# Half of the GRU's gates computed in the first stage and loaded by the node update

### What does this kernel compute?

```python
def L0(h, edge_indices, edge_attr, W1, b1, W2, b2, W_ih, b_ih, W_hh, b_hh):
    row, col = edge_indices[0], edge_indices[1]
    edge_in = concatenate([h[row], h[col], edge_attr], axis=-1)
    msg = relu(edge_in @ W1.T + b1) @ W2.T + b2
    agg = segment_sum(msg, row, num_segments=3125)
    gx = agg @ W_ih.T + b_ih
    gh = h @ W_hh.T + b_hh
    xr, xz, xn = split(gx, 3, axis=-1)
    hr, hz, hn = split(gh, 3, axis=-1)
    r, z = sigmoid(xr + hr), sigmoid(xz + hz)
    n = tanh(xn + r * hn)
    return (1.0 - z) * n + z * h

h = maximum(layernorm(x), 0.0)          # x: 3125 nodes x 256
x = x + L0(h, ...)                      # 50000 edges
h = maximum(layernorm(x), 0.0)
x = x + L1(h, ...)                      # three layers of attention over the edges
```

### What does the change do?

The half of the gates that depends on `h` alone, `h @ W_hh.T` with both biases (768 columns: r and z with `b_ih + b_hh`, and the n part with `b_hh`), is computed in the first stage as a further piece, `gates0`, at pieces 2 and 5; the edge product moves to pieces 1 and 4. ScalarE copies the gates from their banks and stores them as `h0_gates`, where it stored the transpose of `h`. The node update loads those rows in place of the transpose, TensorE computes only the half that depends on the sums, and VectorE adds the loaded half. The two additions of biases in the update go.

```diff
-        h0Td = dram("h0T", (NPAD, HID))
+        h0gd = dram("h0_gates", (NPAD, 3 * HID))
...
+            sp.dma_start(gate_rows, a["b_gate"]).then_inc(pr["weights"], 16)
...
-            for v, w in ((brz, a["b_ih"][0:512]), (brzh, a["b_hh"][0:512]), (bxn, a["b_ih"][512:768]),
-                         (bhn, a["b_hh"][512:768])):
-                sp.dma_start(v, row_of(w)).then_inc(node_loads, 16)
+            sp.dma_start(bxn, row_of(a["b_in3"])).then_inc(node_loads, 16)
...
-                    need_sp(n1["gate_psum"], i, i * 2, s - 1)
-                    sp.dma_start(ghTf[s], rows(h0Td, b)).then_inc(n1_hT[s], 16)
+                    need_sp(n1["n_pre"], i, i * 2, s - 1)
+                    sp.dma_start(ghg[s], rows(h0gd, b)).then_inc(n1_hT[s], 16)
...
-                    need(act_, n0["pq_psum"], i, i * 2, s - 1)
-                    need(act_, n0_hT[s], i, 0, i * 16)
+                    need(act_, n0["gate_psum"], i, i * 2, s - 1)
                     hold(act_)
                     sc_.activation(hTf[s], banks[s][:, 0:256], ACT.Copy).then_inc(n0["hT"], 1)
-                    act_.wait_ge(n0["hT"], i * 2 + (s + 1))
-                    act_.dma_start(rows(h0Td, b), hTf[s]).then_inc(n0_hT[s], 16)
...
+                    act_.wait_ge(n0["gate_psum"], i * 2 + (s + 1))
+                    need(act_, n0_hT[s], i, 0, i * 16)
+                    hold(act_)
+                    sc_.activation(hgate[s][:, 0:512], banks[2 + s][:, :], ACT.Copy)
+                    sc_.activation(hgate[s][:, 512:768], banks[s][:, 256:512], ACT.Copy).then_inc(n0["gates"], 1)
+                    act_.wait_ge(n0["gates"], i * 2 + (s + 1))
+                    act_.dma_start(rows(h0gd, b), hgate[s]).then_inc(n0_hT[s], 16)
...
-            v.wait_ge(node_loads, 64)
-            v.tensor_tensor(brz, brz, brzh, ALU.add).then_inc(n1["vstep"], 1)
-            v.wait_ge(n1["vstep"], 1)
+            v.wait_ge(node_loads, 16)
...
                     v.wait_ge(n1["gate_psum"], b + 1)
+                    v.wait_ge(n1_hT[s], i * 16 + 16)
                     hold(v)
-                    v.tensor_tensor(rz[s], banks[2 + s][:, :], brz, ALU.add).then_inc(n1["rz_pre"], 1)
-                    st(v.tensor_tensor(gt, banks[4 + s][:, 256:512], bhn, ALU.add))
+                    v.tensor_tensor(rz[s], banks[2 + s][:, :], ghg[s][:, 0:512], ALU.add).then_inc(n1["rz_pre"], 1)
                     v.wait_ge(n1["rz"], b + 1)
-                    st(v.tensor_tensor(gt, gt, rz[s][:, 0:256], ALU.mult))
+                    hold(v)
+                    st(v.tensor_tensor(gt, ghg[s][:, 512:768], rz[s][:, 0:256], ALU.mult))
...
             def rows0(i, s):
                 pe.wait_ge(n0["hT"], i * 2 + (s + 1))
                 if not isinstance(i, int):
-                    pe.wait_ge(n0["pq"], (i * 2 + (s - 1)) * 5)
+                    pe.wait_ge(n0["gates"], i * 2 + (s - 1))
...
+            def gates0(i, s):
+                pe.wait_ge(n0["pq"], (i * 2 + (s + 1)) * 5)
+                hold(pe)
+                for out_, cs in ((banks[2 + s][:, :], slice(0, 512)), (banks[s][:, 256:512], slice(512, 768))):
+                    for k in range(2):
+                        mm(out_, hT[s][:, k, :], wgate[:, 2 + k, cs], start=k == 0, stop=False)
+                    t = mm(out_, ones[0:2, :], gate_rows[:, cs], start=False, stop=True)
+                t.then_inc(n0["gate_psum"], 1)
+
             def node_piece(i, at_):
-                if at_ in (0, 3):
-                    turned0(i, at_ // 3)
-                elif at_ in (2, 5):
-                    rows0(i, at_ // 3)
+                if at_ < 6:
+                    (turned0, rows0, gates0)[at_ % 3](i, at_ // 3)
...
                 pe.wait_ge(n1["aggT"], b + 1)
-                pe.wait_ge(n1_hT[s], (b // 2) * 16 + 16)
                 if b > 1:
                     pe.wait_ge(n1["n_pre"], b - 1)
-                for j, (src, w) in enumerate(((aggT[s], 0), (aggT[s], 1), (ghT[s], 2), (ghT[s], 3))):
-                    mm(banks[2 + s][:, :], src[:, j % 2, :], wgate[:, w, 0:512], start=j == 0, stop=False)
+                for j in range(2):
+                    mm(banks[2 + s][:, :], aggT[s][:, j, :], wgate[:, j, 0:512], start=j == 0, stop=False)
                 mm(banks[2 + s][:, :], cts[s][0:1, :], fb[:, 0:512], start=False, stop=True)
-                for part in range(2):
-                    src = (aggT, ghT)[part][s]
-                    for j in range(2):
-                        t = mm(banks[4 + s][:, 256 * part:256 * (part + 1)], src[:, j, :],
-                               wgate[:, 2 * part + j, 512:768], start=j == 0, stop=j == 1 and part == 1)
-                    if part == 0:
-                        mm(banks[4 + s][:, 0:256], cts[s][0:1, :], fb[:, 512:768], start=False, stop=True)
+                for j in range(2):
+                    mm(banks[4 + s][:, 0:256], aggT[s][:, j, :], wgate[:, j, 512:768], start=j == 0, stop=False)
+                t = mm(banks[4 + s][:, 0:256], cts[s][0:1, :], fb[:, 512:768], start=False, stop=True)
                 t.then_inc(n1["gate_psum"], 1)
```

More of the change, by code:

```diff
@@ L285, in gnn @@
         acc1u = at(work, 0, NWIN * HEADS, WIN)
-        ghT = [at(node, 256 * s, 2, P) for s in range(2)]
-        ghTf = [node[:, 256 * s:256 * s + 256] for s in range(2)]
+        hgate = [ring[:, 3 * HID * s:3 * HID * (s + 1)] for s in range(2)]
+        gate_rows = ring[0:2, 2640:2640 + 3 * HID]
+        ghg = [ring[:, 256 + 3 * HID * s:256 + 3 * HID * (s + 1)] for s in range(2)]
         gh = [node[:, 512 + 256 * s:768 + 256 * s] for s in range(2)]
@@ L298, in gnn @@
         cts = [accr[0:4, 4096 + P * s:4096 + P * (s + 1)] for s in range(2)]
-        brz, brzh = ring[:, 0:512], ring[:, 512:1024]
-        bxn, bhn = ring[:, 1024:1280], ring[:, 1280:1536]
+        bxn = ring[:, 0:256]
         iw = at(ring, 0, 2, HID)
@@ L338, in gnn @@
         pr_attr, pr_scat = sems("pr_attr", 2), sems("pr_scat", 2)
-        n0 = events("n0", "h hT_psum hT pq_psum pq")
+        n0 = events("n0", "h hT_psum hT pq_psum pq gate_psum gates")
         n0_x, n0_h, n0_hT, n0_q = (sems(f"n0_{w}", 2) for w in ("x", "hst", "hTst", "qst"))
@@ L456, in _ @@
                 load_attr(m)
-            after(pr["weights"], 144)
+            after(pr["weights"], 160)
             barrier(sp, B_PREP)
@@ L523, in _ @@
             pairs(sp, load_gate)
-            after(node_loads, 64)
+            after(node_loads, 16)
             barrier(sp, B_N1)
@@ L844, in nodes0 @@
                     act_.dma_start(rows(qrows, b), qst[s]).then_inc(n0_q[s], 16)
+                    act_.wait_ge(n0["gate_psum"], i * 2 + (s + 1))
[5 more added lines that the diff above has]
+                    act_.dma_start(rows(h0gd, b), hgate[s]).then_inc(n0_hT[s], 16)
+            act_.wait_ge(pr["blank"], 16 * ITERS)
             pairs(act_, nodes0)
@@ L951, in _ @@
             entry_turned(1)
-            act_.wait_ge(node_loads, 96)
+            act_.wait_ge(node_loads, 48)
             entry_hidden(0)
@@ L1037, in _ @@
             opening(LAYERS - 1)
-            act_.wait_ge(node_loads, 160)
+            act_.wait_ge(node_loads, 112)
             def hidden_relu(b):
@@ L1245, in update0 @@
                     b = i * 2 + s
-                    st = Steps(v, n1["vstep"], b, 7, 1)
+                    st = Steps(v, n1["vstep"], b, 6)
                     v.wait_ge(n1["gate_psum"], b + 1)
+                    v.wait_ge(n1_hT[s], i * 16 + 16)
                     hold(v)
-                    v.tensor_tensor(rz[s], banks[2 + s][:, :], brz, ALU.add).then_inc(n1["rz_pre"], 1)
-                    st(v.tensor_tensor(gt, banks[4 + s][:, 256:512], bhn, ALU.add))
+                    v.tensor_tensor(rz[s], banks[2 + s][:, :], ghg[s][:, 0:512], ALU.add).then_inc(n1["rz_pre"], 1)
                     v.wait_ge(n1["rz"], b + 1)
-                    st(v.tensor_tensor(gt, gt, rz[s][:, 0:256], ALU.mult))
+                    hold(v)
+                    st(v.tensor_tensor(gt, ghg[s][:, 512:768], rz[s][:, 0:256], ALU.mult))
                     st(v.tensor_tensor(gt, gt, banks[4 + s][:, 0:256], ALU.add))
@@ L1267, in _ @@
             pairs(v, update0)
-            stats_v(Steps(v, n1["vstep"], 0, 0, 1 + 7 * BLOCKS), stats1, pr["var"], pr["root"], 2)
+            stats_v(Steps(v, n1["vstep"], 0, 0, 6 * BLOCKS), stats1, pr["var"], pr["root"], 2)
             barrier(v, B_N1)
@@ L1451, in _ @@
             opening(LAYERS - 1)
-            v.wait_ge(node_loads, 160)
+            v.wait_ge(node_loads, 112)
             for p in range(PAIRS1):
@@ L1514, in _ @@
             ranks(0)
-            pe.wait_ge(pr["weights"], 144)
+            pe.wait_ge(pr["weights"], 160)
             def turned0(i, s):
@@ L1711, in _ @@
             entry_turn(1)
-            pe.wait_ge(node_loads, 96)
+            pe.wait_ge(node_loads, 48)
             entry_hidden(0)
@@ L1849, in _ @@
             opening(LAYERS - 1)
-            pe.wait_ge(node_loads, 160)
```

(4 more changed lines are left out.)

### Where does the old version spend its time?

One profiled execution on the slowest core, in us unless ns is written; L12 is line 12 of the kernel. 1 busy time (PEld: TensorE's weight loads), 2 busy tenths in 40 slices (PEclk: granted clock), 3 DMA queues, 4 the chain that ended last, 5 costly groups with the idle time before them and its releaser, 6 DMA issues.

```text
span 4905.0 us, 140191 instructions
## 1 busy us (share of the span) xinstructions
PE 3750.3 (76%) x36172; PEld 2916.0 (59%) x36173; DVE 3289.4 (67%) x9314; ACT 1244.3 (25%) x2644; POOL 2973.1 (61%) x3107
## 2 busy tenths in 40 slices
PE   6132332677777797788888888888888889999988
PEld 4021111455555444577777755777777567777776
DVE  9444444466666554488888845888888458888874
ACT  0011110344444312222222222222222222222223
POOL 3355555777777312677777714777776147777751
PEclk7566666778788898999999999999999999999999
DMA  9322222678875213566666034666651346666412
GB/s 372 104 76 71 77 71 74 123 144 143 139 144 95 56 61 98 163 166 175 171 167 160 12 94 133 165 177 167 169 144 14 102 138 171 177 169 172 119 31 69
DMA packets 625196, 621.88 MB, mean 127 GB/s; under 512 B 430255, under 2 KB 490079, under 8 KB 620353
## 3 DMA queue, kind: packets, MB, share of 16 engines
q0 software_dynamic: 196448, 443.25, 33.0%
q1 hardware_dynamic: 417408, 167.04, 15.6%
q10 hardware_dynamic: 11232, 10.23, 0.6%
HBM read 671.77 MB, written 123.01 MB: 162 GB/s over the span
## 4 chain that ended last, share of the span: by engine, by line
PE 43%; issue 12%; DVE 7%; DMA 7%; ACT 6%; POOL 4%; DVEq 1%; ACTq 1%; POOLq 0%; SPq 0%
PE bank L1752 14%; PE bank L1766 6%; ACT side L979 5%; PE bank L1748 5%; POOL ring L720 4%; DMA ring<-dst_rows,work 4%; PE bank L1734 4%; DVE work L1315 3%; PE bank L1671 3%; PE bank L1802 3%; DMA work<-edge_records 2%; PE bank L1681 2%; PE bank L1647 1%; PE bank L1806 1%; DVE bank L1323 1%
## 5 line engine op out<-in xcount | busy, mean ns | idle before, releaser
L783 POOL DMA_INDIRECT ring<-kv_rows,work x1776 | 1772.3, 998 | 595.7 <-issue 436.7
L1752 PE MATMUL bank<-big,side 128*128 x7104 | 1058.9, 282 | 0.0
L1752 PEld LDWEIGHTS bank<-big,side 128*128 128x128 f32 x7104 | 936.1, 192 | 48.8
L720 POOL DMA_INDIRECT ring<-dst_rows,work x592 | 591.0, 998 | 190.9 <-issue 161.9
L1748 PE MATMUL bank<-neg,work 128*128 128x256 bf16 x1776 | 484.3, 273 | 214.9 <-ACT side L979 207.9
L1315 DVE TENSOR_REDUCE work<-bank 128x32 f32<-128x512 f32 x888 | 578.4, 681 | 56.2 <-PE bank L1752 50.7
L1368 DVE TENSOR_TENSOR work<-bank,work 128x1024 f32<-128x1024 f32 x444 | 543.5, 1224 | 15.3
L1734 PE MATMUL bank<-ident,ring 128*128 128x128 f32 x3552 | 513.5, 282 | 52.6 <-DMA ring<-kv_rows,work 37.5
L1339 DVE TENSOR_TENSOR work<-work,bank 128x64 f32 x1776 | 392.1, 221 | 222.2 <-DVE work L1339 101.6
L968 ACT ACTIVATE work<-work 128x64 f32<-128x64 f32 x444 | 114.0, 257 | 1671.8 <-DVE work L1326 1668.1
L1766 PE MATMUL bank<-work,ring 128*64 128x64 f32 x14208 | 513.5, 225 | 28.2 <-DVE work L1368 15.4
(11 more groups left out here) (244 smaller groups left out, 4770.7 us busy)
## 6 DMA issues: line engine op xcount, KB each, us to landing
edge_records<-ring POOLq DMA_DIRECT2D x37, 1024.0 KB, 41.1
work<-edge_records SPq DMA_DIRECT2D x148, 256.0 KB
ring<-kv_rows,work POOLq DMA_INDIRECT x1776
kv_rows<-side SPq DMA_DIRECT2D x75, 256.0 KB, 2.0
work<-edge_packs SPq DMA_DIRECT2D x444, 40.0 KB
hiddenT<-ring POOLq DMA_DIRECT2D x75, 128.0 KB, 2.0
ring<-dst_rows,work POOLq DMA_INDIRECT x592
big<-big SPq DMA_DIRECT2D x36, 256.0 KB, 3.2
```

The costliest lines, as they stand in the source:

```text
L720: pool.indirect_dma_start(qg[t], None, qrows, bass.IndirectOffsetOnAxis(ap=rec[g][:, k, R_DST:R_DST + 1].bitcast(I32), axis=0), bounds_che ...
L783: pool.indirect_dma_start(kv[t], None, kvrows, bass.IndirectOffsetOnAxis(ap=index[g][:, k:k + 1].bitcast(I32), axis=0), bounds_check=live_ ...
L1752: m = mm(banks[2 + z][:, cs + 8 * WIN * j:cs + 8 * WIN * (j + 1)], kT[k][:, P * j:P * (j + 1)], q, start=False, stop=j == 1)
```

### What were the times without the change?

| | before |
|---|---|
| median of 3 runs | 4908.54 us (4906.96 to 4912.9) |
| profiled execution | 4906.67 us, span 4905.0 us |
| granted TensorE clock, mean | 0.892 of full speed |
| busy in the span | PE 76%, PEld 59%, DVE 67%, ACT 25%, POOL 61% |
| 300 to 860 us (first stage, second part) | PE 186.16 us busy, DVE 247.02, ACT 62.57, POOL 312.46; clock 0.63 |
| 1665 to 1905 us (node update) | PE 218.77 us busy, DVE 116.76, ACT 41.90, POOL 28.45; clock 0.96 |

### What did the forecast say?

It took the first stage's serial rank chain, ending in GpSimd's scatter, to set the program's length: 4908 + 140 (first stage) - 32 (saving in the node update) = 5016 us, range 4965 to 5060.

### Did it help?

The edit cost 3.5% of the run time.

The change makes the kernel slower: 5078.95 us (5076.93 to 5085.18, four runs) against 4910.37 us (4906.96 to 4912.9), a ratio of 1.0346 (95% interval 1.033 to 1.0362), or +168.6 us. The forecast was slower too, but 5016 us.

The account below looks back on a forecast made before the run.

Parts of the forecast that it names:

- the direction: Whole kernel: predicted slower, at 5016 us; chances slower 0.93, same 0.02, faster 0.05.
- the mechanism of the first stage: First stage: each turn is a serial chain ending in GpSimd's scatter, so whatever lengthens the rank chain lengthens the program.
- the wait for ScalarE's copies: First stage, ahead of the new gates: TensorE waits until ScalarE has emptied the bank, some 2 us after the rows product.
- the one ahead of the second block's turning: First stage: existing wait of 2.94 us stays, as ScalarE must copy the gates before normalising the second block.
- the term of the first stage: First stage: 9 to 12 us added a turn, 10.8 likely, over 13 turns: +140 us.
- the node update: Node update and its loads: saving of 32 us after the clock's cost.
- products that show once per two blocks: Node update: each block loses 3.0 us of TensorE, showing once per two blocks: 13 x 3.0 = 39 us saved.
- loads at the start: Start of the node update: about 6 us of loads saved.
- the clock: Node update: more idle makes more low-clock products (5.40 us against 3.70 for eight), costing some 13 us.
- the cycle through the store of the counts: Node update: two blocks take 16.86 us in a cycle through the counts' store, for which ScalarE waits.

### Why the kernel became slower, and by more than forecast

**The main cause.** The gate products were put between the rounds of the rank chain, which is serial and sets the length of the first stage. That stage's last scatter moved from 869.2 to 1031.2 us, +162.0 us of the measured +168.6; GpSimd's wait for the records, which the chain feeds, grew by as much, from 288.4 to 450.6 us. With the same products, copies and stores issued behind the chain's last rank product, where TensorE waits anyway, the last scatter was back at 869.5 us and the kernel took 4919.6 us. The work is free there; only its place cost time.

**Right: the direction, the place and the mechanism of the first stage.** The forecast said that each turn is a serial chain, that the scatter's idle time is no room for it because the scatter waits for that chain, and that the new piece adds its products and the wait for ScalarE's copies. The trace after shows that: a wait of 1.54 us and 4.6 us of gates at the high clock (6.1 and 6.2 where they begin at the low one), twice in a turn. One wait was read too long: the one ahead of the second block's turning was to stay at 2.94 us and came down to 1.78.

**Mis-sized: the term of the first stage.** It was put at 10.8 us a turn, 140 us over thirteen turns; it was 12.5 us a turn, 162 us. The turn at 768 us grew by 10.7 us, as put; there both blocks' gates ran at TensorE's higher level (2.4 GHz). But in seven of the thirteen turns the gates of one block or of both began at the lower level (1.2 GHz). In the turn at 829 us their first four records took 3.43 and 3.50 us instead of 1.96, and the chain 39.2 us instead of 34.2; some 3 of these 5 us are in the gates, the rest in the older products between them. GpSimd's wait for the records grew by 13.3 to 18.0 us in those seven turns and by 8.9 to 10.2 us in the other six. Why the clock was low in just these turns stays open.

**Wrong: the node update.** The forecast took 32 us off: 39 us of products that show once per two blocks, 6 us of loads at the start, less 13 us for the clock. The loads came out about right: the first addition of gates came 23.1 us after the last gather of the edge stage instead of 27.5 us. The products brought nothing: from first to last addition the update went from 218.8 to 229.9 us. Two steps failed.

The first is the cycle's length. The forecast let the cycle through the store of the counts close over two blocks (a buffer of counts is used by every second block). But in ScalarE's program the copy of the counts of block b+2 stands ahead of the sigmoid of block b+1, and it waits for the store of block b's counts, which GpSimd issues only behind block b's new rows. So it closes once per block. ScalarE's timeline in the kernel before (start, duration, line, idle before):

```profile
1741.04 0.27 ACT L906 ACTIVATE work<-bank 4x128 f32<-4x128 f32 x1 [5.25 <-DMA counts<-work]
1741.21 0.61 ACT L911 ACTIVATE work<-work 128x512 f32<-128x512 f32 x1
...
1749.20 0.27 ACT L906 ACTIVATE work<-bank 4x128 f32<-4x128 f32 x1 [4.99 <-DMA counts<-work]
1749.83 0.63 ACT L911 ACTIVATE work<-work 128x512 f32<-128x512 f32 x1 [0.35 <-DVE work L1249]
```

From one sigmoid (1741.21) to the next copy of counts (1749.20) are 7.99 us without any gate product in the path; two blocks took 16.86 us from 1741.36 us on, 8.43 us each. Shorter products could win only the few tenths between, and with the clock held up they won 7.8 us over 26 blocks. With the counts stored ahead of the new rows the update took 163.9 us in the changed kernel and 202.9 us in the kernel before: only without this cycle does the removed work show, as 39 us between the two kernels. The store's landing is a good part of the cycle: 2 KB take 1.8 us before and 2.1 us after. The Trainium skill, DMA: Bandwidth & Descriptors, section on the anatomy of one DMA, puts the fixed part of a transfer at about 2 us whatever its size; these traces agree, with 1.8 and 2.1 us for 2 KB.

The second is the clock. In the changed kernel TensorE stood still for the copy of the counts ahead of 17 of the 26 blocks, 40.5 us in all (9.5 us before the change); its granted clock fell from 0.97 to 0.62 in the update, and four records of the gate products took 3.78 us instead of 1.98 at the higher level. Less work thus took longer: with two products a block put in that nothing uses, the clock was 0.98 and the update 211.0 us, 18.9 us shorter. The forecast knew this effect and priced it at 13 us, but as a deduction from a gain that was not there. The two durations that it priced it from do not tie the low clock to idle time either: eight records took 5.40 us behind an idle 0.47 us, and 3.70 us behind 0.54. That these waits alone lowered the clock is not shown: with the two products put in, TensorE still waited 40.5 us for that copy, though never longer than 2.1 us instead of 4.3, and with the counts stored first, where it waited 12.2 us for it, the clock was 0.79. The Trainium skill, TensorE: Matmul & The Clock Gate, section on HAM oscillation, tells of a kernel whose TensorE waits for transfers between groups of products and starts each group throttled; here it waits for a copy that waits for a transfer, and the trace agrees, with a clock of 0.62 in the update.

**The sum.** From the kernel before to the kernel after: first stage +162.0, edge stage -1.2, start of the update -4.4, update +11.1: +167.5 us, against +168.6 measured. The two profiled executions lie 172.9 us apart; the 5.4 us between are behind the update, and the executions of the kernel before alone differ by 5.9 us. Forecast were +140 for the first stage and -32 for the update and its start, which came out as +162.0 and +6.7.

### What carries over to other kernels?

Work moved to an "idle" engine must go where the engine waits, not where another engine waits for it: within a chain of short rounds every inserted microsecond is paid, and just behind the chain it was free. Before pricing a saving, follow the cycle that returns a buffer through every engine that works in order; here a store of 2 KB behind a larger one set the pace of a stage that looked bound by products. And a stage in which TensorE loses work but not its waits can lose its clock too, as here from 0.97 to 0.62. The gates behind the chain and the counts stored first were not run together.

### What did the runs show of the hardware that was not expected?

TensorE's clock fell to 0.62 in a stage in which the engine was still busy for 189.2 of 235.9 us, and rose to 0.98 when two useless 128x512 products per block were put in. More records then took less of TensorE's time, 169.8 us of 217.0, while its waits for the copy of the counts stayed at 40.5 us in all.
